# The causal mask as matmuls added to the scores instead of a minimum on the weights

## The diff under test

Each diagonal score call is followed by two bf16 matmuls, one for each head, which multiply an identity with a matrix that holds -1e30 where the key is later than the query, and add the result to the first 128 columns of the scores. The minimums on VectorE, their semaphore and their constant are gone, and so are chunk 0's dummy matmuls. The two warm-up matmuls at the start have 256 columns instead of 384.

```diff
-B_ID, B_TRI = 0, 128
-N_B = 256
+B_ID, B_TRI, B_LATER = 0, 128, 256
+N_B = 384
...
                 for i, (kb, w0) in enumerate(key_blocks(c)):
-                    if kb < TPC * c:
-                        continue
-                    slot = probs_slot(i)[:, :, w0:w0 + P]
-                    dve.wait_ge(exp_done, k0 * 2 + (3 + 2 * (i + 1)))
-
-                    nc.vector.tensor_tensor(slot, slot, cs[:, C_TRI:C_TRI + P].unsqueeze(1).broadcast_to([P, 4, P]),
-                                            ALU.min).then_inc(mask_done, 1)
-                    if masked(c, i) == 3:
+                    if kb >= TPC * c and masked(c, i) == 3:
                         normalize(c, g)
...
             for _ in range(WARM_UP):
-                nc.tensor.matmul(ps[:, 7, 0:3 * P], ident, cs[:, 0:3 * P], start=True, stop=True)
+                nc.tensor.matmul(ps[:, 7, 0:2 * P], ident, cs[:, 0:2 * P], start=True, stop=True)
...
                 pe.wait_ge(exp_done, k0 * 2 + (n - back(c, n) + 4))
-                if c == 0:
-                    keep_clock(1, 2 * score_buffer(c, n))
+                diagonal = kb >= TPC * c
                 for v in range(2):
...
+                if diagonal:
+                    w0 = P * (kb - TPC * c)
+                    for v in range(2):
+                        ins = nc.tensor.matmul(ps[:, 2 * score_buffer(c, n) + v, w0:w0 + P], cb[:, B_ID:B_ID + P], cb[:, B_LATER:B_LATER + P],
+                                               start=False, stop=True, skip_group_check=True)
                 ins.then_inc(s_done, 1)
...
                 pe.wait_ge(exp_done, k0 * 2 + (3 + 2 * (i + 1)))
-                if kb >= TPC * c:
-                    pe.wait_ge(mask_done, TPC * (G * c + g) + masked(c, i))
...
+    cb[:, B_LATER:B_LATER + P] = np.where(k > q, -1e30, 0.0)
```

More of the change, by code:

```diff
@@ L51 @@
 W_FIRST = W_O
-C_ID, C_SAME, C_TRI, C_BLK, C_HM, C_CQ, C_SQ, C_CK, C_SK = 0, 128, 256, 384, 512, 528, 656, 784, 912
-N_C = 1040
+C_ID, C_SAME, C_BLK, C_HM, C_CQ, C_SQ, C_CK, C_SK = 0, 128, 256, 384, 400, 528, 656, 784
+N_C = 912
 C_FIRST = C_BLK
-B_ID, B_TRI = 0, 128
-N_B = 256
+B_ID, B_TRI, B_LATER = 0, 128, 256
+N_B = 384
 def program(nc, x_in, w_in, c_in, cb_in, krow_in, qrow_in, out):
@@ L154, in program @@
             "g_scores g_max g_turned g_parts g_stored g_rows g_step")
-        s_done, exp_done, mask_done, pv_done, ot_ready, o_turned, o_recip, o_norm = sems(
-            "s_done exp_done mask_done pv_done ot_ready o_turned o_recip o_norm")
+        s_done, exp_done, pv_done, ot_ready, o_turned, o_recip, o_norm = sems(
+            "s_done exp_done pv_done ot_ready o_turned o_recip o_norm")
         att_psum, att_ready, y_psum, y_added = sems("att_psum att_ready y_psum y_added")
@@ L1015, in constants @@
     k, q = np.arange(P)[:, None], np.arange(P)[None, :]
-    c[:, C_TRI:C_TRI + P] = np.where(k <= q, f(3e38), f(0))
     c[:, C_SAME:C_SAME + P] = (k // SIDE == q // SIDE) & (k % PAIRS == q % PAIRS)
```

## What the kernel has to compute

```python
attn = jnp.einsum('bhqd,bhkd->bhqk', Q, K) / jnp.sqrt(jnp.float32(HD))   # HD = 8, H = 16, S = 2048
rel = jnp.minimum(pos[None, :] - pos[:, None], 0)
attn = jnp.where(causal, attn + slopes[:, None, None] * rel, -jnp.inf)
attn = jax.nn.softmax(attn, axis=-1)
out = jnp.einsum('bhqk,bhkd->bhqd', attn, V) 
```

## Where the time went without the edit

| | |
|---|---|
| median of 3 runs | 405.98 us (404.26 to 406.93) |
| profiled execution, its time and its span | 404.26 us, 402.2 us |
| TensorE busy (matmuls) | 364.3 us, 91% |
| ScalarE busy | 325.8 us, 81% |
| VectorE busy | 145.7 us, 36% |
| chain that ended last | TensorE 53%, ScalarE 28%, VectorE 11% |

### Its profile

The page is one execution under the profiler, slowest core; times in us unless marked ns, Lnnn a source line. Parts: engine busy times, 40 slices in busy tenths (PEclk is TensorE's granted clock), DMA queues, the critical chain, the costliest instruction groups (busy, mean ns, idle before and its releaser), DMA issues.

```text
span 402.2 us, 6845 instructions
## 1 busy us (share of the span) xinstructions
PE 364.3 (91%) x2720; PEld 159.3 (40%) x2720; DVE 145.7 (36%) x393; ACT 325.8 (81%) x452; POOL 39.6 (10%) x56
## 2 busy tenths in 40 slices
PE   3958999999999999999899999999999989788795
PEld 1633333333333232322232232232232657788664
DVE  5621444323323020212121030030120479897975
ACT  2624567999999999999999999999999595784672
POOL 4500000000000000000000000000000154450340
PEclk9995899999999999999999999999999999899999
DMA  8444564510000000000000000000000300000002
GB/s 284 123 150 146 152 211 127 171 30 2 0 2 0 2 2 0 2 0 2 0 2 2 0 2 0 2 0 2 0 2 2 106 0 0 3 2 0 2 26 80
DMA packets 12018, 16.47 MB, mean 41 GB/s; under 512 B 944, under 2 KB 7472, under 8 KB 11824
## 3 DMA queue, kind: packets, MB, share of 16 engines
q1 hardware_dynamic: 11984, 16.00, 12.8%
HBM read 6.56 MB, written 2.62 MB: 23 GB/s over the span
## 4 chain that ended last, share of the span: by engine, by line
PE 53%; ACT 28%; DVE 11%; issue 5%; DMA 1%; POOL 1%; SPq 0%; DVEq 0%
PE ps L841 21%; ACT probs L425 21%; PE ps L826 13%; PE ps L717 5%; ACT x L425 5%; PE ps L849 3%; DVE ot L603 2%; PE ps L909 2%; PE ps L765 2%; PE ps L712 2%; PE ps L730 2%; DVE stats L502 1%; ACT scr L436 1%; DMA cs<-in_consts 1%; DVE scr L658 1%
## 5 line engine op out<-in xcount | busy, mean ns | idle before, releaser
L425 ACT ACTIVATE probs<-ps 128x1024 f32<-128x1024 f32 (+3 forms) x240 | 203.8, 945 | 30.7 <-PE ps L826 30.1
L826 PE MATMUL ps<-qr,kr 38*128 38x512 f32 (+3 forms) x640 | 128.8, 446 | 7.3 <-ACT probs L425 6.0
L841 PE MATMUL ps<-probs,vaug 128*9 128x512 f32 (+3 forms) x960 | 111.9, 538 | 3.6 <-DVE probs L598 1.2
L826 PEld LDWEIGHTS ps<-qr,kr 38*128 38x128 f32 x640 | 55.7, 186 | 136.4 <-ACT probs L425 95.0
L425 ACT ACTIVATE x<-ps 128x1024 f32<-128x1024 f32 (+2 forms) x80 | 66.8, 908 | 0.1
L603 DVE COPY ot<-ps 128x512 f32<-128x512 f32 x16 | 11.1, 691 | 131.4 <-PE ps L841 131.4
L353 POOL TENSOR_TENSOR rstd<-veps,neghalf 128x4 f32<-128x4 f32 x16 | 17.0, 1062 | 342.0 <-DVE veps L508 342.0
L598 DVE TENSOR_TENSOR probs<-probs,cs 128x512 f32<-128x512 f32 x36 | 24.8, 688 | 51.6 <-ACT probs L425 51.6
L717 PE MATMUL ps<-w,scr 128*128 128x128 f32 x288 | 36.9, 284 | 1.8 <-DVE scr L660 1.3
L717 PEld LDWEIGHTS ps<-w,scr 128*128 128x128 f32 x288 | 35.1, 198 | 5.9 <-issue 4.0
L841 PE MATMUL ps<-x,vaug 128*9 128x512 f32 (+2 forms) x320 | 36.5, 528 | 0.0
(11 more groups left out here) (90 smaller groups left out, 219.6 us busy)
## 6 DMA issues: line engine op xcount, KB each, us to landing
x<-in_x SPq DMA_DIRECT2D x8, 256.0 KB, 4.1
qr<-parts_mid SPq DMA_DIRECT2D x16, 128.0 KB
kr<-parts_mid SPq DMA_DIRECT2D x16, 128.0 KB
qr<-probs SPq DMA_DIRECT2D x8, 128.0 KB
kr<-probs SPq DMA_DIRECT2D x8, 128.0 KB
qr<-parts_last SPq DMA_DIRECT2D x8, 128.0 KB
kr<-parts_last SPq DMA_DIRECT2D x8, 128.0 KB
out_y<-x SPq DMA_DIRECT2D x4, 256.0 KB, 2.3
```

What stands on the lines that cost most here:

```text
L425: nc.scalar.activation(slot[:, 2 * u:2 * u + 2, w0:CH], ps[:, b:b + 2, w0:CH], ACT.Exp).then_inc(exp_done, 1)
L826: ins = nc.tensor.matmul(ps[:, 2 * score_buffer(c, n) + v, w0:CH], kr[kb // TPC][a:a + ROWS, j, P * (kb % TPC):P * (kb % TPC + 1)], qr[c][ ...
L841: ins = nc.tensor.matmul(ps[32 * v:32 * v + V1, 6, w0:CH], vaug[:, kb, V1 * h:V1 * (h + 1)], probs_slot(i)[:, v, w0:CH], start=(i == 0), s ...
```

## Measured

Slower: a run takes 3.6% more time than it did.

| | before | changed |
|---|---|---|
| median of 12 runs | 406.75 us (404.26 to 416.27) | 430.14 us (420.71 to 440.03) |
| ratio, 95% interval | | 1.0357 (1.0291 to 1.0422) |
| profiled execution, its time and its span | 404.26 us, 402.2 us | 436.46 us, 434.4 us |
| TensorE busy | 364.3 us | 401.3 us |
| ScalarE busy / VectorE busy | 325.8 / 145.7 us | 331.4 / 104.5 us |

The changed kernel is slower; 1.0357 on 406.75 us is 421.3 us. How long chunk 0 stays at 1.2 GHz, half of full speed, differs from run to run in both kernels; the ratio leaves out the runs with a long such stretch, which are ten of the changed kernel's twelve and the profiled execution among them, so what follows compares runs of like granted clock, or stretches in which the granted clock was 1.00, full speed.

The account below looks back on a forecast made before the run. It took TensorE to bound chunk 0, and TensorE and ScalarE to be nearly full in chunks 1 to 3. Pairs' 21 us, 12 us of it staying, less 2 us gave 10 us on 406: 416 us, 8 in 10 between 408 and 424.

Parts of the forecast that it names:

- 416 us, slower by 10 us: Whole kernel: 12 us added in chunks 1 to 3 less 2 us credited, on 406 us; slower by over 1% given 0.78.
- The minimum is off the path, credit 2 us: VectorE: 64 minimums, 44 us, removed; the weighing waited for them only 1.2 us in three places, so 2 us credited.
- In chunk 0 the pairs replace the dummies one for one: Chunk 0, TensorE: 32 mask pairs take the place of 32 dummy matmuls of 0.22 us each, so no change.
- A pair costs 0.22 us: TensorE, diagonal score calls: each mask pair taken at 0.22 us, so 96 pairs add 21 us in chunks 1 to 3.
- The picture of two equal matmuls with a load each: Mask pair on TensorE: two 128-column matmuls, each with its own weight load, streaming the dummy's 256 columns with one more load.
- 9 us of idle TensorE can hide part of it: Chunks 1 to 3: TensorE's 9 us of idle time hides part of the pairs' 21 us, and 12 us stay.
- The way that was named for no loss: Weight loads hide behind streams, a pair costs 0.11 us, 10.6 us vanish into idle 9 us; about 405 us; within 1% given 0.15.

## Afterwards

### Why the prediction was right in its direction and short in its size

The main cause: 96 pairs of mask matmuls in chunks 1 to 3, eight in each of twelve groups, lie on the path with their full price. Chunks 1 to 3 grew by 24.2 us, from 246.1 to 270.3 us, at full clock; with these pairs alone left out the groups' periods were those of before (28.16 against 28.17 us in chunk 3) and the kernel took 402.62 us, level with the kernel before (ratio 1.0034, 0.9957 to 1.011).

- **"416 us, slower by 10 us."** The direction was right. The ratio of 1.0357 gives 421.3 us, 14.5 us more than before; at a granted clock of 0.993 the changed kernel took 420.71 us and the kernel before 400.84 us, 19.9 us apart. The medians of all runs are 23.4 us apart. The forecast was short of all of these. That 421.3 us lies in the stated range of 408 to 424 us is in part luck: it rests on the changed kernel's two runs at a granted clock of 0.993 and 0.995, set against runs of the kernel before of which the profiled one had 0.977. At like clock the gap is 20 to 23 us (the second from 428.07 us at 0.979 against a mean of 405.5 us at 0.978), past the 18 us of the range's upper end.
- **"The minimum is off the path, credit 2 us."** Right. With the minimum taken away and nothing put in its place the periods of chunks 1 to 3 stayed within 0.03 us, and the three groups of chunk 0 that can be compared lost about 0.46 us each, 1.4 us (1.8 us if the first did too).
- **"In chunk 0 the pairs replace the dummies one for one."** Right: a group took 7.56 us with pairs and 7.57 us with dummies, both without the minimum, at full clock. The dummies are not what the loss is about: with the pairs kept and the dummies put back the kernel took 435.82 us, and chunk 0's groups were 1.29 us longer.
- **"A pair costs 0.22 us."** The pair itself holds TensorE for 0.21 to 0.22 us, but it costs 2.04 / 8 = 0.255 us of a group, and the timeline shows some pairs parting two score calls that overlapped before: calls of 384 and 512 columns went together in 0.60 us, and took 0.38 and 0.43 us with the pair between them, 0.21 of the 0.3 us by which a group grew beyond eight bare pairs. Chunks 1 to 3 grew by 24.2 us where the 96 pairs were forecast at 21. The picture of two equal matmuls with a load each was wrong too: with one of the two matmuls the price was still 0.20 us, so the second costs 0.056 us. The Trainium skill's page "TensorE: Matmul & The Clock Gate", section "Back-to-back issue gap", has the isolated spacing of matmuls at the higher clock as N / 2.4 + 2.5 ns, which for 128 columns gives an estimate of 55.8 ns. For the second matmul this case's runs agree with 56 ns, and for the first they show 200 ns, over three times that.
- **"9 us of idle TensorE can hide part of it."** This step failed, and it is the larger miss: 9 us were taken off, and hardly any was hidden. TensorE was idle for 9.7 us in chunks 1 to 3 before and for 8.0 us after the change, and each group grew by 2.04 us in chunk 1, 2.04 in chunk 2 and 2.06 in chunk 3. The idle time was there, but not where the pairs stand. Beside the diagonal blocks TensorE runs matmul after matmul and ScalarE waits for it; the idle piece of a group of chunk 3, 0.84 us in both kernels, comes late in the group, where ScalarE sets the pace. With the same eight pairs moved to the last full blocks a group grew by 1.10 us in chunk 2 and 0.65 us in chunk 3, so there 0.9 and 1.4 us of the price did vanish. Between the diagonal blocks of chunk 1 it stayed at 1.82 us. An average of busy shares over a chunk had been read as if work could be moved freely within it.

With these steps put right the sum is 24.2 - 1.4 = 22.8 us, which fits the 20 to 23 us at like clock. The way that was named for no loss, loads that hide behind the streams and a pair at 0.11 us, came true only for the second matmul.

### What to carry to other kernels

Free time of an engine counts only in the stage where the new work stands: look at which engine waits for which in that stretch of the timeline, and not at the mean busy share. A short matmul put between others costs mainly its turn (here 0.20 us for the first, 0.056 us for the one behind it), so count turns before columns (other widths of the pair were not tried), and put them where they don't part calls that overlap. Work taken from an engine that nobody waits for gives back only the few places where somebody did, here 1.4 to 1.8 us for 44 us of VectorE.

### What the runs showed of the hardware

- A pair with 32 rows of weights costs what a pair with 128 rows does: periods of 15.03, 22.36 and 30.19 us against 15.07, 22.41 and 30.23 us, and loads of 92 ns against 97 ns in chunks 1 to 3. The Trainium skill's page "TensorE: Matmul & The Clock Gate", section "LDWEIGHTS (loading the stationary operand)", says that the columns of a load set its time and not its rows, and its rule, the columns divided by 1.2, gives an estimate of 107 ns for 128 of them. These runs agree on the rows, and their loads are somewhat shorter.
- TensorE's granted clock fell to half, 1.2 GHz, in the wait for the rows at the start of chunk 0, where TensorE stood idle for 4.1 us (before) and 2.0 us (changed). In these two profiled executions it came back at 43 us and at 65 us, with TensorE busy in between. With the pairs moved to full blocks, and no dummies either, the profiled execution had chunk 0 at full clock throughout (1.00 from 24 to 62 us). Runs of one kernel spread from 0.949 to 0.995 (changed) and from 0.948 to 0.997 (before), and from 440 to 421 us and 414 to 398 us with it; putting the dummies back showed no gain beyond that spread. What decides the length of the stretch stays open.
